# A list of 48 expert places over three weight buffers in turn, and expert weights asked for in pieces of 1024 columns

### What does this kernel compute?

```python
# attention: 16 heads of 64, a state matrix W per head, token by token
x = x + delta_net(layernorm(x))          # W += beta * (v - W k) k^T ; o = W q ; o @ Wout
# experts: 16, two for each token
xt = layernorm(x)
logits = xt @ Wg.T + bg
top_vals, top_idx = top_k(logits, 2);  rw = softmax(top_vals)
gu = einsum('th,ehf->tef', xt, Wgu) + bgu        # Wgu: 16 x 1024 x 2048, f32
gate = minimum(gu[..., ::2], 7); up = clip(gu[..., 1::2], -7, 7)
gated = (up + 1) * gate * sigmoid(1.702 * gate)
out_e = einsum('tef,efh->teh', gated, Wd) + bd   # Wd: 16 x 1024 x 1024, f32
x = x + sum over the token's two experts of rw * out_e
```

### Which lines change?

The list gets 48 places, and while no expert needs more than three places, expert e owns places 3e to 3e+2 (otherwise the list is packed as before, in groups of three). Group g of three places uses buffer g mod 3, so a buffer is refilled after three places and used again six places later. Expert 2 is loaded at the end of attention, as a third preload. The preloads are asked for in pieces of 1024 columns, eight for each transfer of before. In the first microseconds the first transposes no longer stand behind the loads of x tiles 2 to 7, which wait for `wk` and `wv`. The read-back of x moves from place 44 of 47 to place 44 of 48.

```diff
-LA, LB, LC = 16, 15, 16
-NTL = LA + LB + LC
+PER = 3
+NBUF = 3
+PIECES = 8
+NTL = PER * E
 def walk():
-    order = [(0, 0, 0), (1, 0, NTL - 1)]
-    for k in range(LB):
-        order += [(0, k + 1, k + 1), (1, k + 1, NTL - 2 - k), (2, k, LA + k)]
...
+    place_of = [(n // PER % NBUF, n // PER // NBUF * PER + n % PER) for n in range(NTL)]
+    following = [n + 1 if n % PER < PER - 1 else n + 1 + PER * (NBUF - 1) for n in range(NTL)]
...
         def sp_prog(sp):
-            for n, (lo, hi) in enumerate(XG):
-                if n >= 2:
-                    sp.wait_ge((d_wk, d_wv)[n - 2], 16)
+            def first_x(lo, hi):
                 for t in range(lo, hi):
                     sp.dma_start(out=xs(t), in_=xr[:, t, :]).then_inc(d_x[t], 16)
+            first_x(0, 2)
...
             turn(0)
+            sp.wait_ge(d_wk, 16)
+            first_x(2, 4)
             turn(1)
+            sp.wait_ge(d_wv, 16)
+            first_x(4, NXS)
...
             def load_gu(st_, e):
                 for h in range(2):
-                    gp.dma_start(out=gu_w[st_][:, 8192 * h:8192 * (h + 1)],
-                                 in_=wgu_d[e * 256:(e + 1) * 256, :].rearrange("(p q) w -> p q w", q=2)[:, h, :]
-                                 ).then_inc((d_g0, d_g1)[h][st_], 16)
+                    src = wgu_d[e * 256:(e + 1) * 256, :].rearrange("(p q) w -> p q w", q=2)
+                    for w in range(0, 8192, 8192 // PIECES):
+                        gp.dma_start(out=gu_w[st_][:, 8192 * h + w:8192 * h + w + 8192 // PIECES],
+                                     in_=src[:, h, w:w + 8192 // PIECES]).then_inc((d_g0, d_g1)[h][st_], 16)
...
                 if i == 1:
-                    load_gu(1, E - 1)
+                    load_gu(1, 1)
...
-                    load_dn(1, E - 1)
+                    load_dn(1, 1)
+                if i == NT:
+                    gp.wait_ge(s_wo, 2 * NT)
+                    gp.wait_ge(s_o, 2 * NT)
+                    load_gu(2, 2)
...
-            gp.wait_ge(s_wix, 6)
-            for st_ in range(2):
+            gp.wait_ge(s_wix, 5)
+            load_dn(2, 2)
+            def check_first(st_):
                 for done in (d_g0, d_g1, d_dn):
-                    gp.wait_ge(done[st_], 16)
-            for n in (0, 1, 4):
+                    gp.wait_ge(done[st_], 16 * PIECES)
                 for h in range(2):
-                    gather_gu(n, h)
-                gather_dn(n)
+                    gather_gu(PER * st_, h)
+                gather_dn(PER * st_)
+            check_first(0)
+            check_first(1)
...
+                if n == PER - 1:
+                    check_first(2)
                 if following[n] is not None:
                     for h in range(2):
                         gp.wait_ge(s_up, 2 * n + h + 1)
                         gather_gu(following[n], h)
...
+            ve.tensor_reduce(out=most[:, 0:1], in_=nt, axis=AX.X, op=ALU.max).then_inc(s_ix, 1)
+            ve.tensor_reduce(out=cb, in_=grid(E), axis=AX.X, op=ALU.add)._wait_ge(s_ix, 3).then_inc(s_ix, 1)
+            ve.tensor_scalar(out=most[:, 1:2], in0=most[:, 0:1], scalar1=float(PER), scalar2=None, op0=ALU.is_le
+                             )._wait_ge(s_ix, 4).then_inc(s_ix, 1)
+            ve.tensor_tensor(out=tbase, in0=iota_3, in1=cb, op=ALU.subtract)._wait_ge(s_ix, 5).then_inc(s_ix, 1)
+            ve.wait_ge(s_ix, 7)
+            ve.scalar_tensor_tensor(out=tbase, in0=tbase, scalar=most[:, 1:2], in1=cb, op0=ALU.mult, op1=ALU.add
+                                    ).then_inc(s_ix, 1)
...
-                if n == NTL - 3:
+                if n == NTL - PER - 1:
```

More of the change, by code:

```diff
@@ L21 @@
 NXS = 8
-XG = ((0, 1), (1, 2), (2, 4), (4, 8))
 EW = 128
-LA, LB, LC = 16, 15, 16
-NTL = LA + LB + LC
+PER = 3
+NBUF = 3
+PIECES = 8
+NTL = PER * E
 NH2 = 2
@@ L31, in walk @@
 def walk():
-    order = [(0, 0, 0), (1, 0, NTL - 1)]
-    for k in range(LB):
-        order += [(0, k + 1, k + 1), (1, k + 1, NTL - 2 - k), (2, k, LA + k)]
[L36 to L41, removed]
+    place_of = [(n // PER % NBUF, n // PER // NBUF * PER + n % PER) for n in range(NTL)]
+    following = [n + 1 if n % PER < PER - 1 else n + 1 + PER * (NBUF - 1) for n in range(NTL)]
+    return place_of, [m if m < NTL else None for m in following]
 def build():
@@ L100, in build @@
         iota_m = place("iota_m", E, F32)
+        iota_3 = place("iota_3", E, F32)
+        step_e = place("step_e", E, F32)
+        most = place("most", 2, F32)
         iota_n = place("iota_n", NTL, F32)
@@ L180, in stream @@
             return place(name + "_gu", 2 * NC8 * D, BF16), place(name + "_dn", NC8 * D, BF16)
-        gu_w, dn_w = zip(stream("sa", off_w), stream("sc", off_c), stream("sb", off_o))
+        gu_w, dn_w = zip(stream("sa", off_w), stream("sb", off_c), stream("sc", off_o))
         top[0] = off_m
@@ L206, in build @@
         end_e = top[0]
[L207 to L212, removed]
+        x_back = [gu_w[1][:, 2048 * t:2048 * (t + 1)].bitcast(F32) for t in range(8)] + [
+            dn_w[1][:, 2048 * t:2048 * (t + 1)].bitcast(F32) for t in range(4)] + [
+            gu_w[2][:, 2048 * t:2048 * (t + 1)].bitcast(F32) for t in range(4)]
+        y_in = [gu_w[2][:, 1024 * k:1024 * (k + 1)] for k in range(8, 16)] + [
+            dn_w[2][:, 1024 * k:1024 * (k + 1)] for k in range(8)] + [
+            gu_w[0][:, 1024 * k:1024 * (k + 1)] for k in range(16)]
         assert max(end_a, end_e) <= nc.sbuf_usable_end, (end_a, end_e)
-        order, following = walk()
+        place_of, following = walk()
         s_iota = sem("s_iota")
@@ L338, in build @@
         TV_RUN = 12
-        IX_EXP, IX_ONE = 8, 9
         def tv(t, step):
@@ L345, in loads_before @@
         def loads_before(n):
-            st_, r, _ = order[n]
-            return r + (1 if st_ == 2 else 2)
+            return place_of[n][1] + 1 + PIECES
         def sp_prog(sp):
-            for n, (lo, hi) in enumerate(XG):
-                if n >= 2:
-                    sp.wait_ge((d_wk, d_wv)[n - 2], 16)
+            def first_x(lo, hi):
                 for t in range(lo, hi):
                     sp.dma_start(out=xs(t), in_=xr[:, t, :]).then_inc(d_x[t], 16)
+            first_x(0, 2)
             sp.wait_ge(s_cst, 4)
@@ L391, in sp_prog @@
             for n in range(NTL):
-                tile = order[n][2]
+                tile = n
                 sp.wait_ge(s_de[0], n + 1)
@@ L427, in pool_prog @@
                     allow_small_or_imprecise_dtypes=True).then_inc(s_con, 1)
+            gp.iota(iota_3, [[PER, E]], channel_multiplier=0,
+                    allow_small_or_imprecise_dtypes=True).then_inc(s_con, 1)
             gp.iota(iota_n, [[1, NTL]], channel_multiplier=0,
@@ L434, in load_gu @@
                 for h in range(2):
-                    gp.dma_start(out=gu_w[st_][:, 8192 * h:8192 * (h + 1)],
-                                 in_=wgu_d[e * 256:(e + 1) * 256, :].rearrange("(p q) w -> p q w", q=2)[:, h, :]
-                                 ).then_inc((d_g0, d_g1)[h][st_], 16)
+                    src = wgu_d[e * 256:(e + 1) * 256, :].rearrange("(p q) w -> p q w", q=2)
+                    for w in range(0, 8192, 8192 // PIECES):
+                        gp.dma_start(out=gu_w[st_][:, 8192 * h + w:8192 * h + w + 8192 // PIECES],
+                                     in_=src[:, h, w:w + 8192 // PIECES]).then_inc((d_g0, d_g1)[h][st_], 16)
             def load_dn(st_, e):
-                gp.dma_start(out=dn_w[st_], in_=wd_d[e * 128:(e + 1) * 128, :]).then_inc(d_dn[st_], 16)
+                for w in range(0, 8192, 8192 // PIECES):
+                    gp.dma_start(out=dn_w[st_][:, w:w + 8192 // PIECES], in_=wd_d[e * 128:(e + 1) * 128, w:w + 8192 // PIECES]
+                                 ).then_inc(d_dn[st_], 16)
             def scatter_ids(t):
@@ L476, in gather_gu @@
             def gather_gu(n, h):
-                st_, _, tile = order[n]
+                st_, tile = place_of[n][0], n
                 gp.indirect_dma_start(
@@ L831, in gate_up @@
             def gate_up(n, g):
-                st_ = order[n][0]
+                st_ = place_of[n][0]
                 grp = 2 * n + g
@@ L1086, in top_spot @@
                                      op0=ALU.is_equal)._wait_ge(s_spot, 6 * n + 3).then_inc(s_spot, 1)
-            ve.wait_ge(s_con, 7)
+            ve.wait_ge(s_con, 8)
             for t in range(NT):
@@ L1095, in dve_prog @@
                              op0=ALU.is_gt).then_inc(s_mask, 1)
-            ve.memset(epv[:, LA:LA + 1], -1.0).then_inc(s_ltri, 1)
-            ve.memset(epv[:, NTL - 1:NTL], float(E - 1)).then_inc(s_ltri, 1)
+            ve.memset(step_e[:, 0:1], 0.0).then_inc(s_ltri, 1)
+            for b in range(1, NBUF):
+                ve.memset(epv[:, PER * b:PER * b + 1], float(b)).then_inc(s_ltri, 1)
             ln_stats(0)
@@ L1163, in dve_prog @@
                                 top_spot(i - 3)
```

(36 more changed lines are left out.)

### Where does the old version spend its time?

The page is one execution under the profiler, slowest core; times in us unless marked ns, Lnnn a source line. Parts: engine busy times, 40 slices in busy tenths (PEclk is TensorE's granted clock), DMA queues, the critical chain, the costliest instruction groups (busy, mean ns, idle before and its releaser), DMA issues.

```text
span 1629.2 us, 46120 instructions; the slowest of 8 cores (1565.9 to 1629.2 us)
## 1 busy us (share of the span) xinstructions
PE 1128.9 (69%) x19337; PEld 865.6 (53%) x19474; DVE 812.4 (50%) x2011; ACT 502.8 (31%) x1205; POOL 296.9 (18%) x312
## 2 busy tenths in 40 slices
PE   0288786888878887543388679969967859666720
PEld 0066564666655665431266557757746747555610
DVE  1066575666766776336045435635533525333338
ACT  0044453444544544221033223313322313222210
POOL 1010011111111111100422223313321313111025
PEclk9989898899999999765599899989988979878875
DMA  9712611112121112950856978997999999999889
GB/s 173 151 22 45 128 45 44 44 45 44 45 45 32 32 32 51 143 86 33 134 106 124 167 145 174 170 169 136 191 182 163 182 175 183 179 176 175 166 284 342
DMA packets 73992, 202.25 MB, mean 124 GB/s; under 512 B 44528, under 2 KB 45040, under 8 KB 66368
## 3 DMA queue, kind: packets, MB, share of 16 engines
q0 software_dynamic: 29344, 142.52, 51.1%
q1 hardware_dynamic: 44448, 56.77, 11.5%
HBM read 671.29 MB, written 33.44 MB: 433 GB/s over the span
## 4 chain that ended last, share of the span: by engine, by line
PE 43%; DMA 20%; DVE 11%; issue 11%; another core or an unknown queue 5%; ACT 5%; POOL 2%; SPq 2%; POOLq 0%; ACTq 0%; DVEq 0%
PE pb L845 8%; PE pb L847 8%; PE pb L866 7%; DMA sb_gu<-wgu,wpi_i 6%; DMA sc_gu<-wgu,wpi_i 5%; PE pb L666 5%; DMA sa_gu<-wgu,wpi_i 4%; PE pb L674 3%; DMA wv_sb<-wv 2%; SPq L364 2%; DVE tt L930 2%; PE pb L578 2%; DVE vch L968 2%; PE pb L556 1%
## 5 line engine op out<-in xcount | busy, mean ns | idle before, releaser
L1262 DVE TENSOR_SCALAR g<-pb,bias_f 128x128 bf16<-128x128 f32 x376 | 105.6, 344 | 343.1 <-PE pb L845 338.1
L1434 ACT ACTIVATE u<-pb,bias_f 128x128 bf16<-128x128 f32 x376 | 107.2, 368 | 455.7 <-PE pb L847 455.7
L845 PE MATMUL pb<-hxT,sa_gu 128*128 128x128 bf16 x1024 | 131.6, 231 | 54.3 <-DMA sa_gu<-wgu,wpi_i 41.1
L930 DVE TENSOR_TENSOR tt<-pb,tt 128x512 bf16<-128x512 f32 x160 | 109.7, 686 | 106.9 <-PE pb L578 90.7
L845 PE MATMUL pb<-hxT,sc_gu 128*128 128x128 bf16 x1024 | 130.4, 229 | 36.5 <-DMA sc_gu<-wgu,wpi_i 34.0
L845 PE MATMUL pb<-hxT,sb_gu 128*128 128x128 bf16 x960 | 123.3, 231 | 44.8 <-DMA sb_gu<-wgu,wpi_i 43.3
L847 PE MATMUL pb<-hxT,sa_gu 128*128 128x128 bf16 x1024 | 131.6, 231 | 12.3 <-issue 12.2
L459 POOL TENSOR_TENSOR tt<-mt,idrep 128x512 bf16<-128x512 bf16 x32 | 36.8, 1151 | 559.6 <-DVE mt L984 559.6
L1330 ACT ACTIVATE mm<-pb 128x512 bf16<-128x512 f32 x160 | 95.0, 594 | 138.6 <-PE pb L556 132.4
L845 PEld LDWEIGHTS pb<-hxT,sa_gu 128*128 128x128 bf16 x1024 | 106.5, 104 | 57.5 <-issue 56.1
L847 PE MATMUL pb<-hxT,sc_gu 128*128 128x128 bf16 x1024 | 130.7, 229 | 4.8 <-issue 4.8
(11 more groups left out here) (212 smaller groups left out, 2344.7 us busy)
## 6 DMA issues: line engine op xcount, KB each, us to landing
oed<-outst SPq DMA_DIRECT2D x47, 256.0 KB
x<-x SPq DMA_DIRECT2D x16, 512.0 KB, 5.1
xsp<-x SPq DMA_DIRECT2D x16, 512.0 KB
sc_gu<-wgu POOLq DMA_DIRECT2D x2, 2048.0 KB
hs<-h2b SPq DMA_DIRECT2D x16, 256.0 KB, 2.3
sa_gu<-wgu POOLq DMA_DIRECT2D x2, 2048.0 KB
sa_gu<-xsp SPq DMA_DIRECT2D x8, 512.0 KB, 7.2
out<-sa_gu SPq DMA_DIRECT2D x8, 512.0 KB
```

Source lines behind the costliest of these rows:

```text
L845: mg = pe.matmul(psum[2 * g][:, f * EW:(f + 1) * EW], gu_w[st_][:, w0:w0 + 128], rhs, start=first, stop=last)
L930: ve.tensor_tensor(out=acc, in0=psum[BC][:, :], in1=acc, op=ALU.add)._wait_ge(s_Tm, lvl(t, k, sub) + 1).then_inc(s_Te, 1)
L1262: ve.tensor_scalar(out=g1[g][:, f * EW:(f + 1) * EW], in0=psum[2 * g][:, f * EW:(f + 1) * EW], scalar1=bias_f[n % 2][:, 4 * g + f:4 * g + ...
L1434: ac.activation(out=u1[g][:, f * EW:(f + 1) * EW], in_=psum[2 * g + 1][:, f * EW:(f + 1) * EW], func=AF.Identity, bias=bias_f[n % 2][:, 8 ...
```

### What were the times without the change?

| what | value |
|---|---|
| median of three runs | 1637.36 us |
| the profiled execution | 1630.77 us, span of its slowest core 1629.2 us |
| spans of the eight cores | 1629.2, 1598.9, 1584.0, 1570.6, 1576.9, 1565.9, 1582.6, 1572.5 us |
| busy, share of the span | PE 69%, PEld 53%, DVE 50%, ACT 31%, POOL 18% |
| moved by GpSimd's DMA queue (q0) | 142.52 MB, 51.1% of 16 engines |
| moved by the hardware queue (q1) | 56.77 MB, 11.5% |
| 800 to 900 us | DMA share 0.66, 122 GB/s, granted clock 0.91 |
| 1000 to 1200 us | DMA share 0.92, 168 GB/s, granted clock 0.94 |
| 1200 to 1400 us | DMA share 0.99, 177 GB/s, granted clock 0.90 |
| 1550 to 1629 us | PE busy 8.89 us, DMA share 0.88, 311 GB/s |

### What happened to the run time?

Change in run time: +6.6%.

The changed kernel took 1747.42 us (median of 4 runs, 1739.69 to 1751.07), against 1639.38 us of the kernel before beside it: a ratio of 1.066 (95% interval 1.0607 to 1.0713). It is slower on every core, 1702.0 to 1748.3 us where it was 1565.9 to 1629.2 us.

What follows compares the result with a forecast made beforehand. In the expert stage TensorE and the DMA engines were both taken as near their limits. The terms -81 - 25 + 10 = -96 us, plus some 10 us of core 0's excess, gave about 1530 us, range 1490 to 1575.

Steps and rivals of the forecast that it cites:

- 16 loads of an expert's weights in place of 18, 13 of them in the stage of the expert places: Expert stage, GpSimd's queue: 16 loads of 6.3 MB are enough, three are made early, so 13 remain there.
- A group of three places costs 42.3 us of TensorE and 44.5 us of DMA: Expert stage: per expert, DMA 35.6 us for weights plus about 9 us for rows and results, nearly matching TensorE.
- A refill now has six places (85 us) to arrive in: Expert stage: weight refills get more time, so about 95 of 111 us of TensorE's gate and up waits go.
- 81 us less: Expert stage: about 95 us of weight waits go, and one more place costs 14 us.
- The two resources taken as a maximum: Expert stage: 44.5 us of DMA against 42.3 us of TensorE per expert; both sides nearly match.
- 25 us gained at the start: Kernel start: first transpose, issued before the waits for weights, is done about 25 us earlier; all of attention moves along.
- 10 us lost by asking for each preload in eight pieces: Attention's last tile and before the first place: GpSimd issues 16 to 24 transfers in a row, 10 us lost.
- Nothing lost at the entry of the expert stage but that: Before the first place: the only loss counted is GpSimd issuing preload pieces, within the 10 us lost.
- Some 10 us gained: Core 0: part of its excess (1629.2 us against 1566 to 1599), from its packed list, may go, some 10 us.
- The tail stays: After 1560 us, behind the expert places: the tail is unchanged.
- Slower if an expert needs more than three places, with about 26 loads: Expert stage: list packed in threes, 23 loads in the stage, about 1800 us; chance of slower overall 0.05.

### Why was the prediction wrong?

The forecast was 1530 us (1490 to 1575), with a chance of 0.91 for faster. Measured were 1747.42 us.

The main cause of the outcome: with the new list, in which each expert has a group of three places, the second and third place of a group still ask for weights that are in the buffer. These gathers move nothing, but TensorE waits for them, and in GpSimd's one queue many of them stand directly behind a real load of 2.1 to 4.2 MB, the next expert's weights. With these 96 empty gathers left out the kernel took 1498.91 us, 0.927 of the kernel before in place of 1.066. With them asked for but not waited for the ratio was 0.935. With the empty gather for the last place's down weights asked for ahead of the real load instead of behind it, 165.4 us of waits for down weights became 5.2 us, the waits for gate and up weights rose from 79.5 to 234.9 us, and the ratio was 1.051.

This is also how the trace is to be read beside the Trainium skill: in "DMA: Bandwidth & Descriptors", section "Two DMAs through the same engine are not ordered", it says that within one queue of a DMA engine descriptors start in order. The trace agrees: an empty gather asked for at 1199.60 us, behind a load asked for at 1191.49 and 1195.51 us, landed at 1219.12 us.

Point by point:

- **16 loads of an expert's weights in place of 18, 13 of them in the stage of the expert places.** Right: GpSimd's queue moved 130.21 MB in place of 142.52 MB.
- **A group of three places costs 42.3 us of TensorE and 44.5 us of DMA.** Near what was reached with the empty gathers left out: 41.9 us a group, at a DMA share of 0.98 to 1.00, as an average over 16 groups of which three had been loaded early. In the changed kernel the average was 55.2 us.
- **"A refill now has six places (85 us) to arrive in", so about 95 of the 111 us of waits go.** This is the step that failed. It counted the transfers that move bytes and their time to be used, and forgot those that move none. Before, a buffer's next gather, full or empty, was asked for when its place was done and was needed three places on, with two other places (28 us) between. A real gate and up load of 4.2 MB takes by estimate 24 us at the 177 GB/s of that stage, so it was mostly over when an empty gather behind it was needed. Now the empty gather is asked for right behind the load and is needed at once, or one place later. (This comparison is worked out from the two programs and their traces; no run changes the kernel before.) TensorE's waits for weights rose from 125.9 us (111.3 for gate and up weights, 14.6 for down weights) to 244.9 us, where 95 us of them were to go, and the places took 99.7 us more in place of 81 us less.
- **The two resources taken as a maximum.** The estimate of 44.5 us let loads and matrix work overlap. The late empty gather delays the down projection, and this delays the asking for the next load: the DMA share fell to 0.66 to 0.69, TensorE's clock to 0.80 to 0.84. Each side waited for the other in turn, and the average group came to 55.2 us, between the larger of the two (44.5 us) and their sum (86.8 us).
- **25 us gained at the start, as the first transposes no longer stand behind the loads of x.** The order was changed as foreseen, but the size was off. The first transposes were asked for at 14.5 us in place of 37.9 us, took 47.7 us in place of some 33 us next to the same weight loads, and were through at 62.3 us in place of 70.8 us: 8.5 us gained. Of these the end of attention does not show all: the first token rows were asked for 2.8 us earlier by the median of the eight cores, and 10.8 us later on the slowest core.
- **10 us lost by asking for each preload in eight pieces.** Not seen: with whole transfers in place of pieces, and the empty gathers left out in both, the ratio was 0.931 against 0.927. The intervals overlap, and 10 us (0.6%) would hardly stand out of them.
- **Nothing lost at the entry of the expert stage but that.** Missed: the third preload, the early load of expert 2, went into the queue ahead of the first token rows. The first place waited 19.7 us for its rows, where it had waited 5.3 us, and then 12.6 us for an empty gather. It began 25.9 us later than before on the slowest core, and 11.3 us later by the median of the eight; what delayed the end of attention on the slowest core by 10.8 us of these stays open. With the empty gathers left out, the two waits fell from 35.1 to 10.8 us when the preload was put behind the token rows, but the time stayed (0.927 in both), as the stage was then bound by DMA.
- **Some 10 us gained, as the slowest core's excess over the others came from its packed list.** Not to be separated: in the profiled executions the spans of the eight cores lie 63.3 us apart before, 46.3 us with the change and 24.1 us with the empty gathers left out.
- **The tail stays.** Nearly: it took 62.9 us in place of 69.4 us.
- **Slower if an expert needs more than three places, with about 26 loads.** That did not happen: ten more loads of 6.3 MB would have brought the queue far above its 130.21 MB. The kernel became slower by another way than this one.

Without its empty gathers the kernel is where the forecast put the change: 0.927 of 1637 us is 1518 us. That is partly luck. There the places took 669.7 us, 113.6 us less than in the profile of the kernel before and not 81 us less, while most of the 25 us at the start did not come; and the kernel before took 1612.58 us beside it and not 1637 us.

### What carries over to other kernels?

Before changing the order of a list, write down for every awaited transfer, empty ones too, what stands ahead of it in its queue when it is asked for, and how soon it is needed. A transfer that moves nothing is as late as the load ahead of it; where its result is known to be in place, leave out both it and the wait. (Here it is known only while no expert needs more than three places.) Where TensorE and the DMA engines both show a third of idle time, neither is the limit: look for a wait by which each holds up the other.

### What did the runs show of the hardware?

- An indirect gather whose 128 indices are all out of range still takes 1.0 us of GpSimd, and 144 packets in the queue: 39360 less 25536 packets, by 96 gathers, between the kernels with and without them. The bytes are the same to 0.05 MB.
- Waits cost twice on TensorE. After 13 us without work the granted clock was 0.50 of 2.4 GHz, its lower level of 1.2 GHz, and the 16 matmuls of a down projection took 6.37 us, against 3.57 us for those that began at 1255.66 us, where TensorE had been at work and the granted clock was 1.00.
- The first tile's transposes gained 8.5 us by being asked for 23.4 us earlier. Beside weight loads at a DMA share of 0.96 to 1.01 they took 47.7 us. By the Trainium skill, "DMA: Bandwidth & Descriptors", section "Queues, rings and completion order", each DMA engine turns between its queues one packet at a time; no run here tells whether that, or something else, set the 47.7 us.
